# Attention and ternary feed-forward layer on one core: paired products, gate tasks in slots 1, 14 and 16, and the rounded inner values copied by ScalarE

## The chip, the cores and the metric

One core of a Trainium2 chip runs the whole program. The metric is the device time of one execution in microseconds (us), the median of several runs. The engines run their own queues in order and wait for each other by semaphores: TensorE (PE, with its weight loads PEld), VectorE (DVE), ScalarE (ACT), GpSimd (POOL) and SyncE (SP), which issues the transfers.

## What is computed

For each of 16 batches `x` of 512 rows by 256 columns, in fp32:

```python
x = x + attn(layernorm(x))
x = x + ffn(layernorm(x))
# attn: c_q = h W_DQ + b, c_kv = h W_DKV + b; 8 heads of 128 + 32 (a rotary part shared by the heads for the keys)
#   scores = q k^T / sqrt(160); softmax; o = attn v; o W_O + b_O
# ffn: Wq = clip(round(W / (mean|W| + 1e-5)), -1, 1) for W1 (1024 x 256) and W2 (256 x 1024)
#   relu(x Wq1^T + b1) Wq2^T + b2
```

## The kernel before

**Folding.** Queries and keys of a head are never made: the product of their weights is folded into a 32-wide matrix ahead (the gate tasks "G0" and "G1", each for four heads, and "GB" for a row of biases, give from `T2` the keys' rows `gst` and `grow`, through `A1` and `A2`). Values of high accuracy are kept as a rounded part and a remainder (`CQX`, `gst[:, 0]` and `gst[:, 1]`, `yh` and `yl`, `hh` and `hl`), both in fp32r, which TensorE takes at its fast rate.

**Steps and slots.** The program runs steps s = -2 to 17, in each of which several batches are at different stages: the layer norm and the keys of batch s + 2 (`st.a`), the maxima of the scores of batch s + 1 (`st.mx`), softmax and attention of batch s (`st.sm`), output product and first half of the feed-forward part of batch s - 1 (`st.out`), and the second half of batch s - 2 (`st.ffn`). Steps 2 to 13 are complete; a loop runs pairs of them. A step has 32 slots. In each slot TensorE makes one tile of scores (L898, 128 x 512 into one of two banks `bST`), which ScalarE turns into `E` (L542, an exponential), and one tile for the maxima (L910, into one of two banks `bMX`), LEAD = 4 slots ahead, which VectorE reduces (L694). TensorE may write a bank when the exponential or maximum of two tiles before is done.

**Tasks.** Further work is put in slots by tables. `TASKS_A` sets TensorE's tasks of the first kind, all through bank `bGA`: X0 and X1 turn the normalized input, K makes `T2` and `CQX`, G1, G0 and GB the gates, V the values (L949), R the row of maxima. `TASKS_F` sets those of bank `bGF`: O0 and O1 (L968, the output product), T0 and T1 (L974, turns of the second norm's result), H0 to H7 (L980 and L981, the inner values), Y0 to Y3 (L989 and L990, 16 matmuls each). Every task waits until the one before has freed the bank. ScalarE does its part of each task in the same slot behind the exponential, VectorE at the place `V_AT` gives (slot, and 0 or 1 for ahead of or behind the maximum), GpSimd at that of `G_AT`. `S_AT` places the layer norms on ScalarE ("ln a", "ln b" for rows of the first norm, two pieces each). The first norm is a chain: statistics and `vareps` on VectorE, `pow` on GpSimd, `nmr` on VectorE, "ln a" and "ln b" on ScalarE, then X0 on TensorE.

**An inner value.** For H0 to H7 ScalarE computes `hid` (L612, a Relu with a bias), VectorE casts it to `hh` (L781), and GpSimd subtracts to get `hl` (L449, at G_AT's place; VectorE does it in the last steps). Y0 waits for all eight `hl`.

**Sums and products.** The denominators (L872, L874) and the products with the values (L883) run as four tiles of 32 columns at once. A group of four heads fills 16 slots; its products of the four key tiles are made one by one, in slots 5, 9, 13 and 17 (and 21, 25, 29 and 1), its denominators in slot 16 (and 0), when all 16 exponentials and the adds of GpSimd (L469) are done.

**Transfers.** SyncE sends for each group of four heads twelve pieces of `gst` and one of `gscr` (the gate's bias rows, by way of memory) to `KS`. Weights are loaded at the start and prepared on chip in step -1.

Of the kernel before, what the change touches and what calls it, by code (L numbers as in the profile page):

```python
# [5 lines left out]
F32 = mybir.dt.float32  # L6
# [12 lines left out]
TASKS_A = {1: "G1", 3: "V", 9: "X0", 11: "X1", 13: "K", 16: "G0", 18: "GB", 30: "R"}  # L19
TASKS_F = {0: "H4", 2: "H5", 4: "H6", 6: "H7", 8: "O0", 10: "O1", 12: "Y0", 14: "Y1", 16: "Y2", 18: "Y3",  # L20
           20: "T0", 22: "T1", 24: "H0", 26: "H1", 28: "H2", 30: "H3"}
LEAD = 4


V_AT = {"LT1": (1, 0), "rec1": (1, 1), "H4": (2, 0), "back1": (2, 0), "un1": (2, 1), "G1": (3, 0),
        "ln stats a": (3, 1), "H5": (4, 0), "ln stats b": (4, 1), "H6": (6, 0), "ln nmr": (7, 0), "H7": (8, 0),
        "O0": (9, 0), "O1": (11, 0), "ln2 stats": (12, 1), "Y0": (13, 1), "K": (14, 0), "Y1": (15, 0),
        "ln2 nmr": (15, 1), "LT0": (17, 0), "G0": (17, 0), "rec0": (17, 1), "Y2": (17, 1), "back0": (18, 0),
        "un0": (18, 1), "GB": (19, 0), "Y3": (19, 1), "T0": (21, 0), "T1": (23, 0), "H0": (26, 0), "H1": (28, 0),
        "H2": (30, 0), "H3": (31, 1)}  # L30

S_AT = {"ln a": 7, "ln b": 8, "ln2 a": 17, "ln2 b": 18}
G_AT = {"pow": 6, "pow2": 14, "b2": 19, "battn": 29, "H4": 3, "H5": 5, "H6": 7, "H7": 9, "H0": 27, "H1": 29, "H2": 31,
# [28 lines left out]
def layer_kernel(nc, x, W_DQ, b_DQ, W_UQ, b_UQ, W_DKV, b_DKV, W_UK, b_UK, W_UV, b_UV, W_QR, b_QR, W_KR, b_KR,  # L62
# [22 lines left out]
    with ctx:  # L85
# [14 lines left out]
        ones32 = sb("ones32", [P, 32])  # L100
        neghalf = sb("neghalf", [P, NT])
# [44 lines left out]
        ob = sb("ob", [P, 2, D])  # L146
# [3 lines left out]
        w1n = Ef[:, 0:2048].rearrange("p (n d) -> p n d", n=NF)  # L150
        w2n = Ef[:, 2048:4096].rearrange("p (n f) -> p n f", n=KD)
        wo = Ef[:, 4096:6144].rearrange("p (h n) -> p h n", h=H)
        wuq = Ef[0:DC, 6144:7168]
        wuk = Ef[0:DC, 7168:8192]
        Sf = esum[:, :, :].rearrange("p h s -> p (h s)")
        wuv = Sf[0:DC, 0:1024]
        LQ = Sf[:, 1024:1288].rearrange("p (h c) -> p h c", h=H)
        RK = Sf[:, 1288:1544].rearrange("p (h c) -> p h c", h=H)
        uvT = Sf[:, 1544:1800].rearrange("p (h c) -> p h c", h=H)
        X0f = x2[0][:, :, :].rearrange("p t d -> p (t d)")  # L160
        AF = X0f[:, 0:GCOLS]
        buv = X0f[:, 264:520].rearrange("p (h c) -> p h c", h=H)
        bsum = X0f[:, 520:776]
        bkT = X0f[:, 776:784]
        bqk = X0f[:, 784:792]
        ones128 = X0f[:, 792:920]
        gsum = X0f[:, 920:922]
        gcol = X0f[:, 922:924]
        grec = X0f[:, 924:926]
        negmagic = X0f[:, 926:927]  # L170
        X1f = x2[1][:, :, :].rearrange("p t d -> p (t d)")
        wqr = X1f[0:DC, 0:256]
        bot = X1f[:, 256:512]
        brow = X1f[0:H, 512:896].rearrange("h (k p) -> h k p", k=3)
        b1row = X1f[0:H, 896:1024]
        wabs = hid[:, :, :].rearrange("p f s -> p (f s)")
        onehot = un[0:H, :, :].rearrange("k g s -> k (g s)").rearrange("k (h p) -> k h p", h=H)

# [7 lines left out]
        TURN = (U, GF, ST[1], ST[0])  # L186
# [5 lines left out]
        w_f1 = sem("w_f1")  # L192
        w_f2 = sem("w_f2")
# [14 lines left out]
        su_pe = sem("su_pe")  # L208
        su_dve = sem("su_dve")
        su_act = sem("su_act")  # L210
# [39 lines left out]
        o_sent = [sem(f"o_sent{i}") for i in range(2)]  # L250
# [7 lines left out]
        N_QK, N_QR, N_K, N_F2, N_O = 4, 2, 8, 3, 4  # L258
# [72 lines left out]
        def _(sp):  # L331
# [19 lines left out]
            at = loads(w_f1)  # L351
            at(w1n, W1.rearrange("(n p) d -> p n d", p=P))
# [4 lines left out]
            at = loads(w_f2)  # L357
            at(w2n, W2.rearrange("(n p) f -> p n f", p=P))
            at(b1row, b1.rearrange("(n p) -> n p", p=P))
            at(b2row[:, :], b2.rearrange("(a n) -> a n", a=1).broadcast_to([P, D]))  # L360
# [4 lines left out]
            at(bot, b_O.rearrange("(a n) -> a n", a=1).broadcast_to([P, D]))  # L365

# [11 lines left out]
            def send(st, t):  # L378
                sp.wait_ge(y_free, (st.s - 2) * NT + t + 1)
                sp.dma_start(out[bass.ds(st.s - 2, 1), t * P:(t + 1) * P, :].rearrange("a p d -> p (a d)"),  # L380
                             ob[:, t % 2, :]).then_inc(o_sent[t % 2], 16)

            def step(st):
# [5 lines left out]
                if st.mx:  # L389
                    p = 1 - st.par  # L390

                    sp.wait_ge(ga_free, a_index(st, "G1") + 1)
                    sp.dma_start(CQS[p][0:3 * DC, :].bitcast(F32), CQX[p][0:3 * DC, :].bitcast(F32)).then_inc(cqs_in, 16)
                    sp.wait_ge(g_sent, (s + 2) * 16)
                    key_rows(p, 1)
                    keys(p, 1)
                if st.ffn:
                    send(st, 0)
                    send(st, 1)
                if st.a:  # L400

                    sp.wait_ge(ga_free, a_index(st, "G0") + 1)
                    keys(st.par, 0)
                if st.ffn:
                    send(st, 2)
# [5 lines left out]
                if st.ffn:  # L411
                    send(st, 3)
                if st.sm:
                    if not st.full and s == 0:
                        sp.wait_ge(su_act, 12)
                        sp.wait_ge(su_dve, 7)
                        sp.wait_ge(su_pe, 12)
                        sp.wait_ge(aw_done, 1)
# [4 lines left out]
                if st.a:  # L423
                    sp.wait_ge(g_sent, (s + 3) * 16)
                    key_rows(st.par, 0)
            steps(sp, step)
            for i in range(2):
                sp.wait_ge(o_sent[i], 8 * NB * NT + 16)

        @block.gpsimd  # L430
        def _(pool):
# [5 lines left out]
            g.memset(ones128, 1.0).then_inc(cst, 1)  # L437
            g.memset(neghalf[:, :], -0.5).then_inc(o_sent[1], 16)
            g.memset(ones32[:, :], 1.0).then_inc(o_sent[0], 16)
            g.memset(negmagic, -MAGIC).then_inc(cst, 1)  # L440
# [3 lines left out]
            pool.wait_ge(cst, 6)  # L444
# [6 lines left out]
            def step(st):  # L451
                s = st.s
                for n in range(SLOTS):
                    if st.a and n == G_AT["pow"]:
# [19 lines left out]
                    if st.sm and n == G_AT["battn"]:  # L474
                        pool.wait_ge(xr_in, (s + 1) * 16)
                        g.tensor_tensor(x2[st.par][:, :, :], x2[st.par][:, :, :],
                                        battn[:, None, :].broadcast_to([P, NT, D]), ALU.add).then_inc(xb_done, 1)
# [7 lines left out]
        def _(act):  # L485
# [12 lines left out]
            def abs_sum(j):  # L498
                act.wait_ge((w_f1, w_f2)[j], 16 * (1, N_F2)[j])
                wait(act, su_act, j)  # L500
# [3 lines left out]
            def other_weights(n):  # L504
                if n == 0:
                    abs_sum(0)
                if n == 4:
                    abs_sum(1)
# [511 lines left out]
```

## Time and profile before

| | before |
|---|---|
| median of 3 runs | 1065.94 us (1063.87 to 1066.99) |
| the profiled execution, its own time | 1064.33 us |
| its span in the trace | 1062.1 us |
| TensorE busy | 943.7 us, 89% |
| VectorE busy | 714.9 us, 67% |
| GpSimd busy | 587.2 us, 55% |
| ScalarE busy | 545.7 us, 51% |
| a steady step (499.5 to 559.8) | 60.3 us |

Busy times are averages over stages with different limits. What a change is worth is read from the stage in which it lies: which wait ends last there. Matmuls overlap, so a time between two starts is the price of one, not its duration.

### The profile page before, as it was taken

Reading aid. Unit: us, or ns where it says so; the run is one execution under the profiler, and the core shown is the slowest. Engines: PE = TensorE matmul, PEld = TensorE weight load, DVE = VectorE, ACT = ScalarE, POOL = GpSimd, SP = SyncE. Lnnn points to the kernel's source line nnn. Section 1 sums busy time; section 2 is a strip of 40 time slices with the busy share of each in tenths; the row PEclk is TensorE's granted clock in tenths of the full one; section 3 lists DMA queues with packets and bytes.
Section 4 is the critical chain, followed back from the end, with each engine's and each line's share of the span. In section 5 each row is a group of like instructions: output and inputs, shape, how many; then the busy total and the mean of one; then the engine's idle time right before and its main releaser. Section 6 shows DMA issues by size and latency. Waiting matters only on the chain.

```text
span 1062.1 us, 17255 instructions
## 1 busy us (share of the span) xinstructions
PE 943.7 (89%) x5034; PEld 566.4 (53%) x5034; DVE 714.9 (67%) x1361; ACT 545.7 (51%) x966; POOL 587.2 (55%) x450
## 2 busy tenths in 40 slices
PE   4487899899999989899998989999998989999897
PEld 2154344565656555465555555565655646564566
DVE  2366658767677676867677676767777676764364
ACT  2234446555555555646465555555465555646432
POOL 1003535737486674737576573747576473759550
PEclk9988989999999999999999999999999999999998
DMA  7212212112021213112131312202121311110100
GB/s 180 74 43 63 72 38 72 39 44 77 25 78 48 81 38 86 44 34 76 28 82 43 86 38 66 64 25 77 37 82 38 91 38 46 56 47 2 40 14 27
DMA packets 51927, 59.39 MB, mean 56 GB/s; under 512 B 9920, under 2 KB 37376, under 8 KB 51808
## 3 DMA queue, kind: packets, MB, share of 16 engines
q1 hardware_dynamic: 51872, 58.80, 20.4%
q14 instruction: 39, 0.32, 0.1%
q8 instruction: 16, 0.26, 0.1%
HBM read 21.28 MB, written 8.91 MB: 28 GB/s over the span
## 4 chain that ended last, share of the span: by engine, by line
PE 66%; DVE 16%; issue 6%; ACT 5%; SPq 2%; DMA 2%; POOL 1%; DVEq 0%; ACTq 0%; POOLq 0%
PE bMX L910 9%; PE bST L898 9%; PE bU L883 9%; PE bGF L989 5%; PE bGF L990 5%; PE bGF L980 4%; DVE shift L694 4%; PE bGF L981 3%; PE bL L872 3%; PE bGA L939 3%; PE bL L874 3%; PE bGF L968 3%; DVE hh L781 2%; SPq L371 2%; ACT xln L547 2%
## 5 line engine op out<-in xcount | busy, mean ns | idle before, releaser
L694 DVE TENSOR_REDUCE shift<-bMX 128x1 fp32r<-128x512 f32 x512 | 346.9, 687 | 179.1 <-PE bMX L910 176.0
L542 ACT ACTIVATE E<-bST 128x512 f32<-128x512 f32 x512 | 295.5, 595 | 282.5 <-PE bST L898 271.2
L910 PE MATMUL bMX<-KS,CQX 98*128 98x512 f32 x512 | 232.0, 457 | 35.9 <-DVE shift L694 21.2
L469 POOL TENSOR_TENSOR esum<-E 128x512 f32<-128x512 f32 x128 | 162.9, 1285 | 129.3 <-ACT E L542 127.6
L898 PE MATMUL bST<-CQS,KS 106*128 106x512 f32 x512 | 229.3, 450 | 0.0
L898 PEld LDWEIGHTS bST<-CQS,KS 106*128 106x128 f32 x512 | 97.5, 191 | 147.8 <-issue 70.5
L469 POOL TENSOR_TENSOR esum<-esum,E 128x512 f32<-128x512 f32 x128 | 163.5, 1289 | 22.5 <-ACT E L542 22.5
L449 POOL TENSOR_TENSOR hl<-hid,hh 128x512 fp32r<-128x512 f32 x116 | 152.9, 1328 | 22.3 <-DVE hh L781 22.3
L910 PEld LDWEIGHTS bMX<-KS,CQX 98*128 98x128 f32 x512 | 100.1, 197 | 85.8 <-DVE shift L694 50.6
L472 POOL TENSOR_TENSOR x<-x,b2row 128x1024 f32<-128x1024 f32 x16 | 38.3, 2395 | 191.4 <-ACT yln L555 191.4
L883 PE MATMUL bU<-E,V 128*32 128x512 f32 x1024 | 139.8, 618 | 0.0
L989 PE MATMUL bGF<-w2T,hh 128*128 128x256 f32 x464 | 116.4, 288 | 6.5 <-POOL hl L449 3.3
L612 ACT ACTIVATE hid<-bGF,b1col 128x512 f32<-128x512 f32 x119 | 81.9, 689 | 72.9 <-PE bGF L981 72.8
L990 PE MATMUL bGF<-w2T,hl 128*128 128x256 f32 x464 | 115.9, 287 | 0.0
L781 DVE CAST hh<-hid 128x512 fp32r<-128x512 f32 x128 | 99.5, 777 | 15.0 <-ACT hid L612 15.0
L980 PE MATMUL bGF<-yh,w1T 128*128 128x512 f32 x238 | 98.2, 413 | 12.0 <-DVE yl L778 10.4
L989 PEld LDWEIGHTS bGF<-w2T,hh 128*128 128x128 f32 x464 | 90.4, 195 | 9.3 <-issue 7.7
L981 PE MATMUL bGF<-yl,w1T 128*128 128x512 f32 x238 | 93.9, 395 | 0.0
L990 PEld LDWEIGHTS bGF<-w2T,hl 128*128 128x128 f32 x464 | 90.6, 195 | 2.3
L738 DVE STREAM_TRANSPOSE un<-bL 128x512 f32<-128x512 f32 x32 | 23.0, 718 | 60.6 <-PE bL L874 60.6
L980 PEld LDWEIGHTS bGF<-yh,w1T 128*128 128x128 f32 x238 | 44.9, 189 | 34.8 <-DVE yl L778 14.4
L968 PE MATMUL bGF<-M,un 128*128 128x256 f32 x248 | 59.6, 383 | 1.9 <-DVE un L748 1.6
(157 smaller groups left out, 1076.3 us busy)
## 6 DMA issues: line engine op xcount, KB each, us to landing
KS<-gst SPq DMA_DIRECT2D x384, 64.0 KB
xln<-in_L_attn_h_t SPq DMA_DIRECT2D x16, 512.0 KB, 4.2
x<-in_L_attn_h_t SPq DMA_DIRECT2D x16, 512.0 KB, 3.7
out<-ob SPq DMA_DIRECT2D x64, 128.0 KB, 1.7
CQS<-CQX SPq DMA_DIRECT2D x16, 192.0 KB, 2.5
E<-in_L_ffn_W SPq DMA_DIRECT2D x2, 1024.0 KB, 6.0
E<-in_L_attn_W_O SPq DMA_DIRECT2D x1, 1024.0 KB
gscr<-grow SPq DMA_DIRECT2D x16, 32.0 KB
```

The lines of the kernel that those rows point to most:

```text
L449: g.tensor_tensor(hl[:, f, :], hid[:, f % 4, :], hh[:, f, :], ALU.subtract).then_inc(hl_done, 1)
L469: g.tensor_tensor(esum[:, j, :], first, E[:, kt, j, :], ALU.add).then_inc(es_done, 1)
L542: a.activation(E[:, kt, j, :], ST[n % 2][:, :], ACT.Exp, scale=SCALE).then_inc(e_done, 1)
L694: v.reduce_max(shift[p][:, t, KM + head:KM + head + 1], MX[m % 2][:, :], AX.X).then_inc(mx_done, 1)
L781: v.tensor_copy(hh[:, i, :], hid[:, i % 4, :]).then_inc(hh_done, 1)
L883: last = mm(U[j * DC:(j + 1) * DC, :], V[p][:, kt, :], E[:, kt, j, :], start=(kt == 0), stop=(kt == NT - 1))
L898: mm(ST[n % 2][:, :], KS[st.par][:, gr * G + j, kt * P:(kt + 1) * P], CQS[st.par][:, :], start=True, stop=True).then_inc(st_full, 1)
L910: mm(MX[m % 2][:, :], CQX[p][:, t * P:(t + 1) * P], KS[p][0:KM, head, :], start=True, stop=True).then_inc(mx_full, 1)
L980: mm(bk[:, :], w1T[:, k, f], yh[:, k, :], start=(k == 0), stop=False)
L981: last = mm(bk[:, :], w1T[:, k, f], yl[:, k, :], start=False, stop=(k == KD - 1))
L989: mm(bk[:, 0:D], hh[:, f, q], w2T[:, f, :], start=(f == 0), stop=False)
L990: last = mm(bk[:, 0:D], hl[:, f, q], w2T[:, f, :], start=False, stop=(f == NF - 1))
```

## The change

The tables put the tasks anew: G1 stays in slot 1; GB goes from slot 18 to 14, ahead of G0 in 16; V from 3 to 4, X0, X1 and K one slot earlier, R from 30 to 29. H4 to H7 move from slots 0, 2, 4, 6 to 2, 4, 6, 8, and O, Y, T and H0 to H3 move with them. T0, T1 and H0 stand in slots 21, 22 and 23, one behind the other. LEAD is 5. The products of a group are made in pairs. `A2` has 128 rows, the upper 64 of zeros. ScalarE makes `hh` right behind `hid` and waits for `hid` first; VectorE's cast is gone. W1 and W2 are loaded in step -1 into other tensors and quantized in step 0, the products of the output weights stay in step -1. The output has four buffers and four semaphores. GpSimd's addition of the attention bias moves from slot 29 to slot 1 of the next step.

```diff
-TASKS_A = {1: "G1", 3: "V", 9: "X0", 11: "X1", 13: "K", 16: "G0", 18: "GB", 30: "R"}
+TASKS_A = {1: "G1", 4: "V", 8: "X0", 10: "X1", 12: "K", 14: "GB", 16: "G0", 29: "R"}
...
-LEAD = 4
+LEAD = 5
...
-S_AT = {"ln a": 7, "ln b": 8, "ln2 a": 17, "ln2 b": 18}
...
+S_AT = {"ln a": 6, "ln b": 7, "ln2 a": 17, "ln2 b": 18}
...
+            g.memset(A2[0:W, :].bitcast(F32), 0.0).then_inc(o_sent[3], 16)
...
                     a.activation(hid[:, i % 4, :], bk[:, :], ACT.Relu, bias=b1col[:, i:i + 1]).then_inc(h_free, 1)
+                    act.wait_ge(h_free, b * NF + i + 1)
+                    a.activation(hh[:, i, :], hid[:, i % 4, :], ACT.Copy).then_inc(hh_done, 1)
...
-                    dve.wait_ge(h_free, b * NF + i + 1)
-                    v.tensor_copy(hh[:, i, :], hid[:, i % 4, :]).then_inc(hh_done, 1)
...
                     if n == 0 and st.out:
                         sums(s - 1, 1)
+                        product(s - 1, 1 - st.par, 1, 2)
+                        product(s - 1, 1 - st.par, 1, 3)
                     if n == 16 and st.sm:
                         sums(s, 0)
-                    if n == 1 and st.out:
-                        product(s - 1, 1 - st.par, 1, NT - 1)
-                    if n >= 5 and n % 4 == 1 and st.sm:
-                        product(s, st.par, (n - 5) // 16, (n - 5) // 4 % NT)
+                        product(s, st.par, 0, 2)
+                        product(s, st.par, 0, 3)
+                    if n in (8, 24) and st.sm:
+                        product(s, st.par, n // 16, 0)
+                        product(s, st.par, n // 16, 1)
...
-                    last = mm(GA[:, :], A2[W:2 * W, c:c + P], T2[W:2 * W, :], start=False, stop=True)
+                    last = mm(GA[:, :], A2[:, c:c + P], T2[:, :], start=False, stop=True)
```

TensorE in slots 16 and 17 of a loop step, before. L872 and L874 are the sums, L883 a product, L898 the scores and L910 the tile for the maxima; L256 and the like set registers for the waits.

```order
L868 ISA
L869 REGISTER_ALU
L872 MATMUL bL<-esum,ones 32x512 x4
L874 MATMUL bL<-E,ones 32x512 x4
L256 REGISTER_ALU
L898 MATMUL bST<-CQS,KS 128x512
L256 REGISTER_ALU
L910 MATMUL bMX<-KS,CQX 128x512
L879 REGISTER_ALU
L883 MATMUL bU<-E,V 32x512 x4
L256 REGISTER_ALU
L898 MATMUL bST<-CQS,KS 128x512
```

The same place in the kernel after (L894 and L896 are the sums, L905 the products, L920 the scores, L932 the tile for the maxima):

```order
L890 ISA
L891 REGISTER_ALU
L894 MATMUL bL<-esum,ones 32x512 x4
L896 MATMUL bL<-E,ones 32x512 x4
L901 REGISTER_ALU
L905 MATMUL bU<-E,V 32x512 x4
L901 REGISTER_ALU
L905 MATMUL bU<-E,V 32x512 x4
L260 REGISTER_ALU
L920 MATMUL bST<-CQS,KS 128x512
```

The products of two key tiles stand directly behind the sums, with no tile of scores between them.

ScalarE in slots 5 to 8 of a loop step, before: exponentials (L542), the Relu of H7 in slot 6 and the two pieces of each norm half (L547).

```order
L541 REGISTER_ALU
L542 ACTIVATE E<-bST 128x512
L541 REGISTER_ALU
L542 ACTIVATE E<-bST 128x512
L609 REGISTER_ALU
L256 REGISTER_ALU
L612 ACTIVATE hid<-bGF,b1col 128x512
L541 REGISTER_ALU
L542 ACTIVATE E<-bST 128x512
L545 REGISTER_ALU
L547 ACTIVATE xln<-xln,nmr,rstd 128x256 x2
```

ScalarE in slots 6 and 7, after (L547 is now the exponential, L552 the norm, L619 the Relu of H6 and L621 the copy):

```order
L547 ACTIVATE E<-bST 128x512
L550 REGISTER_ALU
L552 ACTIVATE xln<-xln,nmr,rstd 128x256 x2
L616 REGISTER_ALU
L260 REGISTER_ALU
L619 ACTIVATE hid<-bGF,b1col 128x512
L620 REGISTER_ALU
L621 ACTIVATE hh<-hid 128x512
L546 REGISTER_ALU
L547 ACTIVATE E<-bST 128x512
L552 ACTIVATE xln<-xln,nmr,rstd 128x256 x2
```

Between the two halves of the norm now stand a Relu and a copy that waits for it.

VectorE in slots 12 to 14, after (L794 is its part of O1, L711 a maximum, L773 and L775 that of K, L685 the second norm's statistics):

```order
L773 SCALAR_TENSOR_TENSOR T<-bGA,bkc,T 64x512
L775 SCALAR_TENSOR_TENSOR CQX<-bGA,bkc,CQX 32x512
L791 REGISTER_ALU
L794 TENSOR_TENSOR x_1<-bGF,x_1 128x512
L710 REGISTER_ALU
L711 TENSOR_REDUCE shift<-bMX 128x1
L741 REGISTER_ALU
L685 BN_STATS stats<-x_1 128x6 x4
```

The statistics stood ahead of K before, and stand behind it and O1 now; Y0's and GB's parts follow.

## Rows read from the trace of the kernel before

**Rows 1.** The page's first part: busy us, share, instructions.

```profile
PE 943.7 (89%) x5034; PEld 566.4 (53%) x5034; DVE 714.9 (67%) x1361; ACT 545.7 (51%) x966; POOL 587.2 (55%) x450
```

**Rows 2.** Stretches: us, then PE, PEld, DVE, ACT, POOL busy, clock, DMA.

```profile
47.50:91.30 43.80, 34.60 (x140) 20.58 (x140) 31.57 (x56) 18.07 (x31) 1.01 (x1) 0.88 0.21 55
499.50:559.80 60.30, 56.01 (x306) 33.84 (x306) 43.71 (x83) 33.17 (x60) 37.52 (x28) 1.00 0.21 57
```

**Rows 3.** Timeline of TensorE, slots 16 to 18: start, us, engine, line, [idle before].

```profile
527.77 1.06 PE L872 MATMUL bL<-esum,ones 128*32 128x512 f32 x8
528.66 1.04 PE L874 MATMUL bL<-E,ones 128*32 128x512 f32 x8
529.63 0.50 PE L898 MATMUL bST<-CQS,KS 106*128 106x512 f32 x1
529.97 0.40 PE L910 MATMUL bMX<-KS,CQX 98*128 98x512 f32 x1
530.30 1.06 PE L883 MATMUL bU<-E,V 128*32 128x512 f32 x8
531.29 0.50 PE L898 MATMUL bST<-CQS,KS 106*128 106x512 f32 x1
531.63 0.39 PE L945 MATMUL bGA<-T,A 128*128 128x512 f32 x1
...
532.71 0.28 PE L989 MATMUL bGF<-w2T,hh 128*128 128x256 f32 x1
```

**Rows 4.** Timeline of TensorE, a steady step: stalls, K, T1 and H0.

```profile
506.46 0.50 PE L910 MATMUL bMX<-KS,CQX 98*128 98x512 f32 x1 [1.05 <-DVE shift L694]
...
510.82 0.66 PE L934 MATMUL bGA<-ident,xln 128*128 128x128 f32 x4 [0.96 <-ACT xln L547]
...
518.45 1.88 PE L939 MATMUL bGA<-xT,wk 128*128 128x512 f32 x4
...
539.00 0.60 PE L974 MATMUL bGF<-ident,yln 128*128 128x128 f32 x4
...
541.11 0.47 PE L980 MATMUL bGF<-yh,w1T 128*128 128x512 f32 x1 [0.57 <-DVE yl L778]
541.42 0.40 PE L981 MATMUL bGF<-yl,w1T 128*128 128x512 f32 x1
541.65 0.40 PE L980 MATMUL bGF<-yh,w1T 128*128 128x512 f32 x1
```

**Rows 5.** Timeline of ScalarE, the same step: norm, Relu, exponentials.

```profile
508.21 1.09 ACT L547 ACTIVATE xln<-xln,nmr,rstd 128x256 f32<-128x256 f32 x2 [1.74 <-DVE nmr L682]
...
545.47 0.69 ACT L612 ACTIVATE hid<-bGF,b1col 128x512 f32<-128x512 f32 x1 [0.66 <-PE bGF L981]
546.05 1.08 ACT L542 ACTIVATE E<-bST 128x512 f32<-128x512 f32 x2
```

**Rows 6.** Timeline of VectorE, the same step.

```profile
507.26 0.91 DVE L682 SCALAR_TENSOR_TENSOR nmr<-mv,rstd 128x4 f32<-128x4 f32 x1
...
517.25 1.40 DVE L668 BATCH_NORM_STATS2 stats<-x 128x6 f32<-128x256 f32 x4
...
522.55 0.74 DVE L756 SCALAR_TENSOR_TENSOR CQX<-bGA,bkc,CQX 32x512 fp32r<-32x512 f32 x1
```

**Rows 7.** Timeline of GpSimd, the same step.

```profile
505.89 1.02 POOL L456 TENSOR_TENSOR rstd<-vareps,neghalf 128x4 f32<-128x4 f32 x1
506.89 2.50 POOL L469 TENSOR_TENSOR esum<-E 128x512 f32<-128x512 f32 x2
```

**Rows 8.** Groups by line: operation, count, busy us, mean ns, idle before.

```profile
L781 DVE CAST hh<-hid 128x512 fp32r<-128x512 f32 x128 | 99.5, 777 | 15.0 <-ACT hid L612 15.0
...
L606 ACT ACTIVATE yh<-bGF 128x512 fp32r<-128x512 f32 x30 | 17.9, 598 | 13.0 <-PE bGF L974 11.9
```

**Rows 9.** Stretches of TensorE in step 15: busy, granted clock.

```profile
984.00:987.00 3.00, 0.70 (x3) 0.91 0.00 0
987.00:990.00 3.00, 3.00 (x16) 0.52 0.00 0
```

## What was predicted, before the change was run

> **What bounds the kernel now.** I read the page first: TensorE is busy for 943.7 of 1062.1 us and ScalarE for 545.7 [rows 1]. A view by stretches then gives the shape. The steady steps 2 to 13 repeat to 0.1 us; one of them (499.5 to 559.8) has TensorE busy 56.0 us, VectorE 43.7, GpSimd 37.5 and ScalarE 33.2 [rows 2], so 12 steps of 60.3 us are 724 us of the span. A step has 32 slots of about 1.9 us. In the timeline a stall shows as an idle time in brackets. Six such stalls, of which three stand in [rows 4], sum to 4.3 us a step; since back-to-back 512-column matmuls start 0.23 us apart but last 0.40, each costs about 0.2 more, so 5.6 us. The other 54.7 us are matmuls at their pitch. TensorE is the bound on average; whether it stays so is a question of single slots, since it may run only two slots ahead of ScalarE's exponentials (two ST banks) and two ahead of VectorE's maxima.
>
> **What the change saves on TensorE.** The products run in four 32-column tiles, all other large matmuls in the whole array. A product alone goes: MX 529.97, product 530.30, ST 531.29, next 531.63. Against a pitch of 0.23 that is 0.10 to go in, 0.99, 0.11 to come out. Two groups behind each other (sums, 527.77, 528.66, ST 529.63) cost 0.89 and 0.97 [rows 3]. So each avoided switch saves 0.10 + 0.11 + 0.09 = 0.30 us. Before there are 10 stretches of tiles in a step (2 sums, 8 products), after 4: 6 x 0.30 = **1.8 us a step**. The second matmul of a gate task used 64 rows, now 128 with zeros. G0 or GB now costs 1.08 us from 531.63 to 532.71 with one MX in it [rows 3]; at the common pitch it would be 0.70. Saved: 0.38 x 3 = **1.1 us**. Bounds: 0 (the gaps come from elsewhere) to 0.4 each. I take the full value: the same gap stands around every narrow matmul. The two add to 2.9 us a step, 35 us in 12 steps, were TensorE's queue never held up.
>
> The Trainium skill (TensorEngine Tiling (Array Packing), Key Properties) says that changing the tiling mode drains TensorE. The gaps of [rows 3] agree with it, and by that rule the sum would be the same 1.8 us.
>
> **What goes to ScalarE.** Eight casts a step leave VectorE (128 in all, mean 0.777 us, 99.5 us) [rows 8] and become ScalarE copies that wait for the activation just before them. The nearest ScalarE row, a 512-column copy into the rounded type, takes 0.598 us [rows 8]; activations in a row start 0.49 to 0.58 us apart [rows 5]. With its own wait, which takes the overlap of 0.1 away, a copy adds 0.6 to 0.7 us; I take 0.65, so 5.2 us a step. ScalarE rises to 38 of 60 us, which looks harmless. It is not, since the copies fall where ScalarE is already full, and ahead of exponentials.
>
> **Slots 25 to 0** (t = 0 is ST25; lags: ST to exponential 0.43, start of an H task to its Relu 1.2). H1 starts at 0.6, Relu 1.8 to 2.5, copy to 3.1, exponentials 26 and 27 to 4.1. H2 starts at 2.5; its Relu 4.0 to 4.7, copy 5.3, exponentials 28 and 29 to 6.3, the copy of task R to 6.8. H3's Relu ends at 7.4, copy 8.1, exponential 30 at 8.6 and 31 at 9.1. ST0 waits for exponential 30, the sums for 31, so they start at 9.1; TensorE has only 7.1 us of work there. New wait: **2.0 us**. Before, the same slots show none.
>
> **Slots 0 to 8.** Sums and two products fill 9.1 to 12.8, and ScalarE idles for lack of scores. Then up to X0 it has E1 to E7, gst, V, three Relus, three copies and four quarters of the layer norm: 7 x 0.5 + 0.6 + 0.25 + 2.1 + 2.0 + 2.1 (1.09 for two quarters [rows 5]), about 10.5 us with gaps, to 23.5. TensorE has 7.5, to 20.3. By that alone X0 comes 3.2 us late. The norm makes it worse. GpSimd's pow stands behind E4, an esum add and H4's remainder; E4 ends at 17.8, two adds of 1.25 us and pow's 1.02 [rows 7] end at 21.4. VectorE's nmr took 0.91 us for four columns, since it ended only with GpSimd's add (507.26 + 0.91 = 508.17; the first of the two adds from 506.89 ends at 508.13) [rows 6, 7]. So nmr ends near 22.7, and "ln a", H6's Relu and copy, E7 and "ln b" follow in this order on ScalarE: xln is done at 26.6. TensorE waits in two pieces (slot 6, then X0), **6.3 us**, where before the stalls at V, 506.46 (1.05), 507.40 and 510.82 (0.96) [rows 4] were 3.9 us by the same count.
>
> **Slots 9 to 24.** K at slot 12 and GB at 14 are closer than K at 13 and G0 at 16: K started at 518.45 [rows 4] and VectorE gave its bank back at 522.55 + 0.74 = 523.29 [rows 6], 4.9 us; TensorE has now 4.4 us of work between: 0.5 wait. G0 at 16 needs VectorE's GB, which is queued behind O1, a maximum, the second norm's statistics (1.40 us and 0.65 behind it [rows 6]), another maximum and Y0: 1.5 wait. Y2 and T0, one slot behind the task that frees their bank: 0.4. T1 and H0 now follow one slot behind; a T task takes 2.1 us round (539.00 to 541.11 [rows 4]) and the slot has 0.9 to 1.0: 1.1 + 1.2, before 0.8. Together **4.7 us**, where before there were 1.7.
>
> **Sum for a step:** 54.7 - 2.9 = 51.8 of matmuls; waits 2.0 + 6.3 + 4.7 = 13.0; 64.8 us, against 60.3: +4.5. Twelve steps: +54. These idle times are also long enough for the clock: after 2.30 us of idle before 986.66 the granted clock was 0.52 of full, that is the 1.2 GHz level, for about 3 us [rows 9]. Once in three steps, 1.5 us lost: +0.5 a step, +6.
>
> The ends of the program. Step -1 took 43.8 us with VectorE busy 31.6 [rows 2]; the quantizing of W1 and W2 (about 5 us of VectorE, 4 of them on the path, and 16 turns in the half clock) goes to step 0, where TensorE and ScalarE have room, and the keys' rows no longer wait for a round trip through memory. Against this, 12 key transfers of 0.6 us now have ten slots to arrive. I take -7 (bounds -14 to +2). Steps 14 and 15 keep the H waits without the first norm: +4. In the last batches nothing else fills ScalarE, and a copy of 0.6 behind each of 12 Relus stands against a cast less on VectorE: +2 at most 7. Output buffers and new places of transfers: nothing, they lie on SyncE whose transfers land slots ahead; were a key group late it would cost 1 to 3 us once a step.
>
> Sum: 1064.3 (the profiled execution, 1.6 below the median) + 54 + 6 - 7 + 4 + 2 = 1123; I say **1122 us**.
>
> The Trainium skill (Perfetto Trace Analysis, Optimizing Scalar/DVE Operations) advises moving work from VectorE to ScalarE when VectorE is saturated, since a fast VectorE mode is quicker otherwise. By its reading this cast should stay, as VectorE is not saturated here; the trace agrees, with 43.7 of 60.3 us. The Trainium skill (SBUF — State Buffer, SBUF: two separate sides) says GpSimd and VectorE's two-port forms lock each other out for a whole instruction; the 0.91 us nmr agrees, and by that rule removing the casts helps GpSimd.
>
> **Rivals.** (1) Faster: the waits are not there because TensorE's queue keeps its lead. This needs ScalarE to be idle when the H groups come, as its 33 of 60 us suggest, and casts that blocked GpSimd to have been what held the norm. Then -2.9 x 12, -7, with 1 us a step of waits given back: about 1030. Decides if a copy adds under 0.2 us to the exponential behind it. Against: one engine runs both in order. (2) Half: only the ScalarE chain holds (X0 3.2 late rather than 6.3) and VectorE's order in slots 14 to 16 costs nothing: -4.6 a step, so the step is as long as before, 1064 to 1080. (3) The clock falls in every step around X0: about 5 us at the 1.2 GHz level with H7 and the product pair in it, 2.3 us lost a step: 1145. For: 3 us of idle, as [rows 9]. Against: the sums and products ahead are dense.
>
> **How the numbers follow.** Forecast 0.60, from 1090 to 1140; rival 3 0.15; rival 2 0.14; rival 1 0.11. About 0.3% is what a measurement tells from no change. Faster is rival 1 and a little of 2: 0.13; same is a part of rival 2: 0.05; slower 0.82. The range leaves out rival 1: 1070 to 1155.
>
> **What would show it.** In the profile after: steps of 64 to 66 us; copies of 0.6 us on ScalarE; an idle before the sums of slot 0 released by an exponential, before X0 by xln, before G0 by VectorE's grow; four tile stretches a step with 0.89 us per group; gate matmuls 0.23 apart. Wrong if steps are near 57 (rival 1), or if X0 waits under 1 us.

## The result, and the profile after

| | before | after |
|---|---|---|
| median | 1064.90 us (1063.73 to 1066.99, 4 runs) | 1185.33 us (1184.62 to 1187.20, 4 runs) |
| ratio, 95% interval | | 1.1131, 1.1107 to 1.1156 |
| the profiled execution's span | 1062.1 us | 1182.8 us |
| mean granted clock of TensorE | 0.96 to 0.98 | 0.91 to 0.92 |
| mean steady step | 60.4 us | 68.3 us |

The changed kernel is 120 us slower, 63 us beyond the forecast and 30 us beyond the upper end of the range. Medians and ratios here and below go by executions in the faster of two states that a program is seen in; of the changed kernels only `a_cast_on_dve` had one outside it (1173.60 us), and that is the one with the profile. The page's first part, to be set beside [rows 1]:

```profile
PE 963.5 (81%) x5036; PEld 593.6 (50%) x5036; DVE 630.7 (53%) x1235; ACT 613.5 (52%) x1096; POOL 575.4 (49%) x452
```

VectorE lost 84 us of work, ScalarE gained 68, and TensorE, which goes into tiles in four stretches a step instead of ten and has no slow matmul in a gate now, is busy for 20 us more. A busy time that rises with less work is a first sign of a lower clock (a part of it is that a matmul behind a wait lasts longer, 0.50 us where one in a row lasts 0.40). The mean step comes from one matmul of each step, the one with `selc` in task V: its first and last start in a window, before (10 steps) and after (8 steps), give 603.7 / 10 = 60.4 and 546.3 / 8 = 68.3 us.

```profile
L949 PE MATMUL bGA<-selc,T x44: 262/263/283, 258.2 to 861.9; 128*128 128x32 f32 x44
```

```profile
L976 PE MATMUL bGA<-selc,T x36: 262/263/284, 281.7 to 828.0; 128*128 128x32 f32 x36
```

**The steps after.** Stretches as in [rows 2]: step 1, two steady steps in a row, and the stretches behind X0 and at the sums in the second of them.

```profile
145.70:212.50 66.80, 55.33 (x230) 28.05 (x230) 36.33 (x72) 32.50 (x59) 31.73 (x24) 0.80 0.16 44
564.50:631.70 67.20, 56.13 (x306) 35.57 (x306) 38.24 (x75) 37.56 (x69) 36.59 (x29) 0.96 0.19 51
631.70:701.10 69.40, 58.32 (x306) 35.87 (x306) 38.16 (x75) 37.66 (x69) 36.72 (x29) 0.92 0.18 49
632.00:637.00 5.00, 4.71 (x17) 2.64 (x21) 0.69 (x1) 2.63 (x5) 3.12 (x3) 0.50 0.00 0
682.00:685.00 3.00, 3.00 (x14) 0.87 (x18) 0.69 (x1) 1.01 (x2) 3.00 (x2) 0.56 0.00 0
```

Steps of 67.2 and 69.4 us alternate. In each, TensorE falls to half speed (the 1.2 GHz level) for about 5 us behind X0, and in every second one again for over 3 us at the sums. Neither VectorE nor ScalarE is near full: 38 us of work each in 67 us.

**TensorE's waits after.** The timeline of the step from one X0 to the next, only its stalls and the blocks of tiles, to be set beside [rows 3, 4]:

```profile
568.23 2.65 PE L905 MATMUL bU<-E,V 128*32 128x512 f32 x16
...
579.66 0.50 PE L972 MATMUL bGA<-T,A 128*128 128x512 f32 x1 [0.35 <-DVE CQX L775]
...
584.51 0.50 PE L972 MATMUL bGA<-T,A 128*128 128x512 f32 x1 [1.24 <-DVE grow L780]
...
587.15 1.90 PE L905 MATMUL bU<-E,V 128*32 128x512 f32 x16
588.98 0.50 PE L920 MATMUL bST<-CQS,KS 106*128 106x512 f32 x1
...
599.77 0.66 PE L1001 MATMUL bGF<-ident,yln 128*128 128x128 f32 x4 [0.94 <-DVE yl L797]
...
601.93 0.47 PE L1007 MATMUL bGF<-yh,w1T 128*128 128x512 f32 x1 [1.03 <-DVE yl L797]
...
614.20 0.50 PE L920 MATMUL bST<-CQS,KS 106*128 106x512 f32 x1 [1.69 <-ACT E L547]
...
618.78 0.40 PE L972 MATMUL bGA<-T,A 128*128 128x512 f32 x1
619.02 0.40 PE L973 MATMUL bGA<-T,A 128*128 128x512 f32 x1
619.25 0.39 PE L932 MATMUL bMX<-KS,CQX 98*128 98x512 f32 x1
...
625.61 0.50 PE L932 MATMUL bMX<-KS,CQX 98*128 98x512 f32 x1 [1.20 <-DVE shift L711]
...
632.29 1.11 PE L961 MATMUL bGA<-ident,xln 128*128 128x128 f32 x4 [4.54 <-ACT xln L552]
```

The forecast followed each slot of a step in order of time; this is called the walk from here on. What the change was to save is there: a pair of products costs 1.83 us (587.15 to 588.98), and the gate's two matmuls and the next follow 0.24 and 0.23 apart. Every wait that the walk named is there too (those at Y2 and T0, forecast 0.4 together, only as gaps of 0.2). The seven idle times in brackets sum to 11.0 us; with 0.2 for each, as in the forecast, 12.4 us a step.

**Around X0 and ahead of the sums.** ScalarE's timeline in slots 29 to 31 and at the norm, to be set beside [rows 5]:

```profile
612.32 0.69 ACT L619 ACTIVATE hid<-bGF,b1col 128x512 f32<-128x512 f32 x1
613.04 0.63 ACT L621 ACTIVATE hh<-hid 128x512 fp32r<-128x512 f32 x1
613.57 1.07 ACT L547 ACTIVATE E<-bST 128x512 f32<-128x512 f32 x2
...
628.45 1.09 ACT L552 ACTIVATE xln<-xln,nmr,rstd 128x256 f32<-128x256 f32 x2 [2.31 <-DVE nmr L699]
```

VectorE and GpSimd ahead of that norm, to be set beside [rows 6, 7]:

```profile
627.13 2.49 POOL L476 TENSOR_TENSOR esum<-E 128x512 f32<-128x512 f32 x2
627.18 1.23 DVE L699 SCALAR_TENSOR_TENSOR nmr<-mv,rstd 128x4 f32<-128x4 f32 x1 [1.02 <-POOL rstd L463]
```

The group of the copy, to be set beside [rows 8]:

```profile
L621 ACT ACTIVATE hh<-hid 128x512 fp32r<-128x512 f32 x128 | 80.7, 631 | 4.1
```

A copy takes 0.63 us between the Relu and the exponentials. The four-column nmr took 1.23 us while GpSimd's first add ran (half of the 2.49 us of two adds, so from 627.13 to about 628.38), and ended 0.03 us behind it. ScalarE sat idle for it for 2.31 us, and TensorE behind both for 4.54 us.

### The profile page after: what moved, and what is told of

The parts are those of the page before. It is cut to its first block, busy times and chain, and to the rows that moved or that the text cites. A ratio compares the mean times of both kernels' runs of the same rounds, so it can differ in the third digit from the quotient of the medians.

```text
span 1182.8 us, 17257 instructions
## 1 busy us (share of the span) xinstructions
PE 963.5 (81%) x5036; PEld 593.6 (50%) x5036; DVE 630.7 (53%) x1235; ACT 613.5 (52%) x1096; POOL 575.4 (49%) x452
## 4 chain that ended last, share of the span: by engine, by line
PE 55%; ACT 15%; DVE 13%; issue 11%; POOL 3%; SPq 1%; ACTq 1%; DMA 1%; DVEq 0%; POOLq 0%
PE bU L905 11%; PE bST L920 6%; PE bMX L932 5%; ACT E L547 5%; PE bGF L1016 4%; ACT hid L619 4%; PE bGF L1017 4%; PE bL L894 3%; PE bGF L1007 3%; PE bL L896 3%; PE bGF L1008 3%; PE bGA L966 2%; ACT xln L552 2%; PE bGA L961 2%; PE bGF L995 2%
## 5 line engine op out<-in xcount | busy, mean ns | idle before, releaser
L711 DVE TENSOR_REDUCE shift<-bMX 128x1 fp32r<-128x512 f32 x512 | 342.3, 686 | 301.1 <-PE bMX L932 299.2
L547 ACT ACTIVATE E<-bST 128x512 f32<-128x512 f32 x512 | 287.0, 591 | 298.9 <-PE bST L920 290.9
L932 PE MATMUL bMX<-KS,CQX 98*128 98x512 f32 x512 | 233.0, 460 | 33.8 <-DVE shift L711 18.9
L920 PE MATMUL bST<-CQS,KS 106*128 106x512 f32 x512 | 226.7, 446 | 27.2 <-ACT E L547 27.0
L920 PEld LDWEIGHTS bST<-CQS,KS 106*128 106x128 f32 x512 | 98.6, 193 | 117.0 <-ACT E L547 54.8
L452 POOL TENSOR_TENSOR hl<-hid,hh 128x512 fp32r<-128x512 f32 x116 | 146.8, 1275 | 0.0
L905 PE MATMUL bU<-E,V 128*32 128x512 f32 x1024 | 140.2, 670 | 0.0
L932 PEld LDWEIGHTS bMX<-KS,CQX 98*128 98x128 f32 x512 | 104.2, 204 | 67.1 <-DVE shift L711 37.1
L619 ACT ACTIVATE hid<-bGF,b1col 128x512 f32<-128x512 f32 x119 | 81.7, 686 | 71.5 <-PE bGF L1008 70.4
L1007 PE MATMUL bGF<-yh,w1T 128*128 128x512 f32 x238 | 104.2, 438 | 17.8 <-DVE yl L797 17.0
L1008 PE MATMUL bGF<-yl,w1T 128*128 128x512 f32 x238 | 100.3, 421 | 0.0
L621 ACT ACTIVATE hh<-hid 128x512 fp32r<-128x512 f32 x128 | 80.7, 631 | 4.1
L961 PE MATMUL bGA<-ident,xln 128*128 128x128 f32 x128 | 27.9, 357 | 66.6 <-ACT xln L552 65.9
L905 PEld LDWEIGHTS bU<-E,V 128*32 128x32 f32 x1024 | 33.6, 124 | 90.3 <-issue 88.0
L1007 PEld LDWEIGHTS bGF<-yh,w1T 128*128 128x128 f32 x238 | 48.8, 205 | 39.8 <-DVE yl L797 21.7
```

What stands on the lines that cost most here:

```text
L452: g.tensor_tensor(hl[:, f, :], hid[:, f % 4, :], hh[:, f, :], ALU.subtract).then_inc(hl_done, 1)
L547: a.activation(E[:, kt, j, :], ST[n % 2][:, :], ACT.Exp, scale=SCALE).then_inc(e_done, 1)
L619: a.activation(hid[:, i % 4, :], bk[:, :], ACT.Relu, bias=b1col[:, i:i + 1]).then_inc(h_free, 1)
L711: v.reduce_max(shift[p][:, t, KM + head:KM + head + 1], MX[m % 2][:, :], AX.X).then_inc(mx_done, 1)
L905: last = mm(U[j * DC:(j + 1) * DC, :], V[p][:, kt, :], E[:, kt, j, :], start=(kt == 0), stop=(kt == NT - 1))
L920: mm(ST[n % 2][:, :], KS[st.par][:, gr * G + j, kt * P:(kt + 1) * P], CQS[st.par][:, :], start=True, stop=True).then_inc(st_full, 1)
```

## The experiments

The walk gave 64.8 us a step, and the step took 68.3. Theory: the walk is right, and the missing 3.5 us are the granted clock, which falls behind the waits. In a diff, `...` stands between places. A second question was what each part of the change brings about, since a sum of waits doesn't say who made them. Each run's ratio is against the kernel before.

**ScalarE's copy undone.** In the kernel after, VectorE casts again.

```diff
-                    act.wait_ge(h_free, b * NF + i + 1)
-                    a.activation(hh[:, i, :], hid[:, i % 4, :], ACT.Copy).then_inc(hh_done, 1)
...
+                    dve.wait_ge(h_free, b * NF + i + 1)
+                    v.tensor_copy(hh[:, i, :], hid[:, i % 4, :]).then_inc(hh_done, 1)
```

> The kernel after, with the cast of the inner values back on VectorE at the places its table still names, everything else as in the kernel after. Theory 1 (ScalarE's copies hold up exponentials and the norm, and the waits let the clock fall): the wait before the sums of slot 0 (1.69 us) goes, X0 comes 1 to 3 us earlier, the clock falls in fewer steps; a step of 68.3 us becomes 62 to 64, the time 1100 to 1130. Rival (the new table of places alone makes the waits: GB and G0, T0, T1 and H0 one behind the other, the norm's chain): the step stays above 66 us and the time above 1155.

Measured: 1159.70 us (1153.04 to 1165.73, 3 runs), ratio 1.0889 (1.0829 to 1.0949). The copy accounts for about 26 us of 120 (with a spread of 12), far less than the theory's 55 to 85: the rival, that the step stays above 66 us and the time above 1155, held. In the profiled execution (1173.60 us) X0 and one steady step read:

```profile
560.62 1.12 PE L961 MATMUL bGA<-ident,xln 128*128 128x128 f32 x4 [1.79 <-ACT xln L552]
```

```profile
551.20:619.50 68.30, 59.96 (x308) 36.74 (x307) 43.04 (x84) 32.67 (x60) 37.35 (x28) 0.90 0.18 50
```

X0's wait fell from 4.54 to 1.79 us, but tiles for the maxima now wait 1.7 and 0.9 us, since VectorE hasn't read the bank that TensorE wants. The idle times of this step sum to 8.2 us in place of 11.0, and yet it took 68.3: the granted clock was 0.90 in it, where the kernel after had 0.96 and 0.92. Where the faster executions gained isn't shown.

**The copy alone.** The kernel before, with that edit the other way round.

> The kernel before with one edit: the rounded inner value is a ScalarE copy behind the Relu, the cast on VectorE is gone; places, pairs and gates as before. Theory 1: each copy delays what is behind it on ScalarE by 0.65 us; in slots 24 to 0 the single products between the H tasks hide it, in slots 1 to 9 two of them stand ahead of the norm's scaling, so X0 comes 1 to 2.5 us later: 1085 to 1110. Rival (the copy is harmless by itself, ScalarE is busy 33 of 60 us): within 5 us of 1065, or faster since GpSimd is no longer blocked by casts.

Measured: 1099.60 us, ratio 1.0334 (1.0305 to 1.0363), within the theory's range. Taken alone, on tables made for the other division of work, the copy costs 35 us. TensorE's X0 shows where; in [rows 4] it waited 0.96 us:

```profile
525.02 1.12 PE L934 MATMUL bGA<-ident,xln 128*128 128x128 f32 x4 [3.31 <-ACT xln L547]
```

Two steady steps, one at full clock and one with half speed behind X0:

```profile
765.90:827.00 61.10, 55.76 (x306) 33.83 (x306) 37.67 (x75) 37.77 (x68) 36.90 (x28) 1.00 0.21 56
639.60:703.20 63.60, 58.27 (x306) 35.11 (x306) 37.68 (x75) 37.76 (x68) 36.90 (x28) 0.95 0.20 54
```

At full clock the copy costs 0.8 us a step (61.1, before 60.3), for two waits of the maxima went while X0's grew. Ten of twelve steady steps took 62.6 to 63.8 us. So most of the 35 us is half speed, and it falls behind the longer wait at X0.

The Trainium skill (Perfetto Trace Analysis, Optimizing Scalar/DVE Operations) says that offloading work to ScalarE may make sense when VectorE is saturated. VectorE was not, at 44 of 60 us in [rows 2], and the move costs time on either kernel.

**Pairs and wide gates alone.** The kernel before with the products in pairs and 128 rows of `A2`, its own tables and cast.

> The kernel before with the two savings on TensorE alone: products in pairs (slots 0, 8, 16 and 24) and the second gate matmul over 128 rows. Theory 1: these are worth 2.9 us a step where TensorE is the bound: 1064 - 35 in the steady steps and some 5 in the others, 1022 to 1035, with a loss of up to 1 us a step where longer bursts of products leave ScalarE without scores. Rival (the pairs themselves make the waits, since 3.7 us without a tile of scores starve ScalarE and VectorE): 1060 or more.

Measured: 1124.09 us, ratio 1.0548 (1.0517 to 1.0578). The theory missed by 90 us with the wrong sign, and its rival, 1060 or more because the pairs make waits, held: the two edits that take work off the busiest engine cost 58 us. So they had to be taken apart.

**Pairs alone.**

```diff
                     if n == 0 and st.out:
                         sums(s - 1, 1)
+                        product(s - 1, 1 - st.par, 1, 2)
+                        product(s - 1, 1 - st.par, 1, 3)
                     if n == 16 and st.sm:
                         sums(s, 0)
-                    if n == 1 and st.out:
-                        product(s - 1, 1 - st.par, 1, NT - 1)
-                    if n >= 5 and n % 4 == 1 and st.sm:
-                        product(s, st.par, (n - 5) // 16, (n - 5) // 4 % NT)
+                        product(s, st.par, 0, 2)
+                        product(s, st.par, 0, 3)
+                    if n in (8, 24) and st.sm:
+                        product(s, st.par, n // 16, 0)
+                        product(s, st.par, n // 16, 1)
```

> The kernel before with the products in pairs (slots 0, 8, 16, 24), nothing else; the gate matmul stays at 64 rows. With both edits the time was 1124. Theory 2 (pairs cluster TensorE's work: the tiles between come too fast for VectorE's maxima and casts, TensorE waits there and the clock falls): the pairs carry all of the loss and more, 1120 to 1145. Rival (the gate matmuls over 128 rows are what costs): 1030 to 1050.

Measured: 1140.09 us, ratio 1.0707 (1.0674 to 1.0740), as the second theory had it. TensorE's timeline of one step has eleven waits where before there were six; the largest:

```profile
521.70 0.50 PE L910 MATMUL bMX<-KS,CQX 98*128 98x512 f32 x1 [1.64 <-DVE shift L694]
...
533.50 0.62 PE L952 MATMUL bGA<-selc,T 128*128 128x32 f32 x4 [2.05 <-DVE gst L766]
...
537.71 0.50 PE L910 MATMUL bMX<-KS,CQX 98*128 98x512 f32 x1 [1.16 <-DVE shift L694]
```

and the stretch behind the first of them ran near half speed:

```profile
522.00:525.00 3.00, 3.00 (x13) 1.08 (x15) 2.30 (x3) 0.69 (x1) 2.64 (x3) 0.59 0.01 3
```

A steady step at full clock and the next, with half speed in it:

```profile
533.50:597.90 64.40, 55.06 (x306) 34.77 (x306) 46.74 (x83) 32.67 (x59) 37.52 (x28) 1.00 0.20 53
597.90:666.60 68.70, 59.49 (x307) 36.51 (x307) 46.80 (x83) 32.55 (x59) 37.48 (x28) 0.93 0.18 50
```

So the pairs cost 4.1 us a step by their waits, what they save taken off (64.4, before 60.3), and 4.3 more in each step in which the clock falls.

**Wide gates alone.** The upper rows of `A2` are set to zero at the start, as in the kernel after; these lines aren't shown.

```diff
-                    last = mm(GA[:, :], A2[W:2 * W, c:c + P], T2[W:2 * W, :], start=False, stop=True)
+                    last = mm(GA[:, :], A2[:, c:c + P], T2[:, :], start=False, stop=True)
```

> The kernel before with the second gate matmul over 128 rows, nothing else. Theory 2: up to 1.1 us a step is saved where TensorE is the bound, less in slot 1, which is followed by a wait for VectorE: 1048 to 1060. Rival (the gaps are not from the narrow matmul, or other waits take all): 1062 to 1067.

Measured: 1048.39 us (1047.87 to 1048.93), ratio 0.9848 (0.9828 to 0.9868), 16.5 us faster than before and within the theory's range; its step is 59.2 us, 1.14 less. This part of the change is a gain by itself.

**Single products in the kernel after.** The pairs edit undone, all else as after.

> The kernel after with the products one by one in slots 1, 5, 9 and so on, as before; everything else as after, the ScalarE copies too. Theory 2: TensorE has 1.8 us more work in a step, but it lies in slots where it waited; X0 comes no later, the clock falls less: 1140 to 1175. Rival (TensorE's own work still counts in full): 1200 to 1225.

Measured: 1124.51 us, ratio 1.0567 (1.0544 to 1.0590): undoing the pairs gives back 61 us, more than any other part; the time is 15 us below the theory's range. X0 still waits for the norm as long, so this wait isn't the pairs' doing:

```profile
535.35 0.66 PE L958 MATMUL bGA<-ident,xln 128*128 128x128 f32 x4 [4.56 <-ACT xln L552]
```

**The clock, one place.** The kernel after with 18 more matmuls, read by nobody, ahead of X0's wait, so that TensorE works where it idled.

```diff
                     if task == "X0":
+                        if st.full:
+                            for _ in range(18):
+                                mm(GA[:, :], A1[:, 0:P], T2[:, :], start=True, stop=True)
                         pe.wait_ge(xln_done, st.s + 3)
```

> The kernel after with 18 extra matmuls of 512 columns in each steady step, made into the bank of X0 while TensorE waits for the normalized input (they are overwritten by X0; nothing reads them). They fill the idle time of 4.5 us and take none of it away. Theory 1 (half the loss that was not forecast is the clock at its 1.2 GHz level after this idle time): X0, H7 and the pair behind it run at full clock, 3.8 us instead of 5.8; 2 us a step, 12 steps: 1155 to 1168. Rival (the clock level costs nothing because other waits follow): 1180 to 1190.

Measured: 1182.88 us (1169.74 to 1186.99, 5 runs), ratio 1.1126 (1.1093 to 1.1160): no change, where 17 to 30 us were expected; the rival's range held the median. In the profiled execution, the quickest of them, five steady steps took 65.0 to 65.1 us and the others 68.2 to 68.3. A step of the second kind, X0 first and then stretches behind H0 and at the sums:

```profile
551.63 0.66 PE L964 MATMUL bGA<-ident,xln 128*128 128x128 f32 x4 [0.38 <-ACT xln L552]
```

```profile
587.00:590.00 3.00, 3.00 (x13) 1.22 (x15) 0.69 (x1) 1.80 (x3) 0.59 (x2) 0.50 0.67 226
602.00:605.00 3.00, 3.00 (x24) 0.66 (x20) 0.55 (x1) 0.59 (x1) 1.68 (x1) 0.67 0.01 3
```

Of X0's idle time 0.38 us are left and the clock holds there. It falls behind T1 and H0 instead (0.94 and 1.03 us idle, 2 us apart), and at the sums. The fall had moved.

**The clock, all places.** 43 such matmuls in a step, ahead of slot 0's and slot 6's waits, X0, G0, T1 and H0.

> The kernel after with extra matmuls in all six waits of a steady step (before ST0, MX of slot 6, X0, G0, T1 and H0; 43 of 512 columns in all, into the bank of the sums while it is free, overwritten later, read by nobody). They take no wait away. With fillers at X0 alone, steps without a fall of the clock took 65.0 us, the others 68.2, and the runs lay from 1170 to 1187. Theory (the clock accounts for 3.3 us of a steady step of 68.3): all steady steps take 65 us, the time is 1140 to 1152. Rival (the fall does not follow from these waits): 1165 or more.

Measured: 1149.05 us (1147.71 to 1150.28), ratio 1.0790 (1.0771 to 1.0809): 36 us faster than after, with more work, and within the theory's range. Nine steps from first to last V, and one of them:

```profile
L989 PE MATMUL bGA<-selc,T x40: 262/263/284, 277.2 to 863.5; 128*128 128x32 f32 x40
```

```profile
537.60:602.70 65.10, 64.02 (x351) 42.54 (x350) 38.19 (x76) 37.63 (x68) 36.87 (x28) 1.00 0.19 53
```

586.3 / 9 = 65.1 us a step, at a granted clock of 1.00. This is the step without half speed, and the walk had 64.8. So 68.3 - 65.1 = 3.2 us a step are the clock's.

**Single products and cast together.** The kernel after without pairs and without copy: the new places of the tasks, LEAD, loads and wide gates remain.

> The kernel after with its products one by one again and with VectorE's cast in place of ScalarE's copy; the new places of the tasks, LEAD, the loads and the wide gates stay. Theory (pairs and copy each cost mostly by themselves): undoing the copy alone gave back 23 us, undoing the pairs 61 us; both 84, so 1101 us, and 1085 to 1110 as idles go that let the clock fall. What then stands above the 1048 us of the kernel before with wide gates is the new places of the tasks: about 50 us, 3 to 4 us in each step. Rival (the places cost nothing by themselves, they only take part in what pairs and copy do): 1045 to 1070.

Measured: 1104.72 us, ratio 1.0377 (1.0360 to 1.0394), within 7 us of what the two parts give when undone one by one (1185 - 26 - 61 = 1098), and in the theory's range. It stands 56 us above the kernel before with wide gates, and this is the price of the new places (with LEAD, the loads and the output buffers, which weren't tried apart, so which of them costs it stays open). One of its waits, 0.97 us in the kernel before with wide gates:

```profile
523.31 0.66 PE L958 MATMUL bGA<-ident,xln 128*128 128x128 f32 x4 [2.84 <-ACT xln L552]
```

**One product moved by one slot.** How can pairs cost 61 us? The kernel before with wide gates, and only the last product of each group behind the sums, not one slot later.

```diff
                     if n == 0 and st.out:
                         sums(s - 1, 1)
+                        product(s - 1, 1 - st.par, 1, 3)
                     if n == 16 and st.sm:
                         sums(s, 0)
-                    if n == 1 and st.out:
-                        product(s - 1, 1 - st.par, 1, NT - 1)
-                    if n >= 5 and n % 4 == 1 and st.sm:
+                        product(s, st.par, 0, 3)
+                    if n >= 5 and n % 4 == 1 and n != 17 and st.sm:
                         product(s, st.par, (n - 5) // 16, (n - 5) // 4 % NT)
```

> The kernel before with wide gates (1048 us alone), and only the last product of each group moved, from slots 1 and 17 to directly behind the sums of slots 0 and 16. Two stretches of tiles fewer in a step: by the switches alone 0.6 us a step, 8 us in 13 steps, 1040. Theory of clusters (TensorE's work at one place starves the slots between): the product moves by one slot only, so nearly nothing is taken from the slots between; 1038 to 1046. Rival (any block of tiles this long, about 2.9 us, delays VectorE's maxima behind it and is lost again): 1050 to 1065.

Measured: 1076.68 us (1075.73 to 1077.02), ratio 1.0109 (1.0092 to 1.0126): 28 us lost against wide gates alone, where the theory of starved slots gave a small gain. Its rival had the direction, and was short by 12 us. The smallest of the edits, it shows best what a moved product does. TensorE and VectorE behind the sums of slot 0:

```profile
563.50 1.04 PE L884 MATMUL bU<-E,V 128*32 128x512 f32 x8
563.75 0.72 DVE L739 STREAM_TRANSPOSE un<-bL 128x512 f32<-128x512 f32 x1 [0.75 <-PE bL L875]
...
565.70 0.69 DVE L695 TENSOR_REDUCE shift<-bMX 128x1 fp32r<-128x512 f32 x1 [1.23 <-PE bMX L911]
...
567.94 0.67 DVE L749 TENSOR_TENSOR un<-bU,un 128x512 f32<-128x512 f32 x1
568.54 0.73 DVE L767 SCALAR_TENSOR_TENSOR gst<-bGA,bG,gst 128x512 fp32r<-128x512 f32 x1
...
569.33 0.62 PE L950 MATMUL bGA<-selc,T 128*128 128x32 f32 x4 [2.03 <-DVE gst L767]
```

The same maximum and V with wide gates alone:

```profile
548.00 0.69 DVE L695 TENSOR_REDUCE shift<-bMX 128x1 fp32r<-128x512 f32 x1 [0.38 <-PE bMX L911]
...
551.67 0.62 PE L950 MATMUL bGA<-selc,T 128*128 128x32 f32 x4 [0.85 <-DVE gst L767]
```

The product now stands ahead of the scores and of the tile for the maxima, so VectorE, which has eight instructions to do between the sums and V (two transposes, the reciprocal, a cast, two maxima, un and gst), sits idle for 1.23 us in place of 0.38 and goes on with that chain later. Then it is TensorE that runs out of work: V waits 2.03 us, 0.85 with wide gates alone. X0's wait rises from 0.97 to 1.66 us, and small ones are added. The clock falls behind V's wait in some steps. Such a stretch, then a step at full clock and the one behind it:

```profile
506.00:509.00 3.00, 3.00 (x10) 2.52 (x10) 1.78 (x4) 0.88 (x2) 0.59 (x1) 0.50 0.42 115
445.30:505.70 60.40, 54.44 (x306) 34.23 (x306) 43.65 (x83) 32.83 (x59) 37.41 (x28) 1.00 0.21 57
505.70:569.30 63.60, 57.44 (x306) 36.20 (x306) 44.45 (x83) 32.85 (x59) 37.57 (x28) 0.95 0.19 54
```

The average step is 61.5 us. At full clock it is 60.4, 1.2 us more than with wide gates alone, or 14 us in 12 steps. So about half of the 28 us is the waits, and most of the other half is half speed behind them.

**Two products moved.** The third too, from slots 13 and 29.

> As the run before it, and the third product of each group too is moved behind the sums, from slots 13 and 29; the first two stay in 5, 9, 21 and 25. By the switches alone 1.2 us a step are saved, 16 us: 1032. Theory of clusters: slots 10 to 15 and 26 to 31 then have no product, six slots of TensorE work of about 0.95 us each against 1.1 to 1.35 that VectorE or ScalarE want, two such stretches in a step: 1.5 to 3 us of waits a step less what is saved, and some of the clock: 1050 to 1080. Rival (only the first two products, missing between the tasks of slots 0 to 8, made the loss): 1030 to 1042.

Measured: 1081.90 us (1081.08 to 1086.50), ratio 1.0170 (1.0148 to 1.0192): 5 us more. The first product behind the sums does most of the harm. The time is 2 us above the range of the theory of starved slots, but the run before it shows that starving isn't needed for most of it. Full pairs on this kernel cost 76 us (1124 - 1048), so some 42 of them come with the pairs in slots 8 and 24, and for these no run tells the two theories apart.

**VectorE's chain shortened.** If V's wait is the length of VectorE's chain behind the sums, reordering that chain must change it.

```diff
-V_AT = {"LT1": (1, 0), "rec1": (1, 1), "H4": (2, 0), "back1": (2, 0), "un1": (2, 1), "G1": (3, 0),
+V_AT = {"LT1": (1, 0), "rec1": (1, 1), "H4": (2, 0), "back1": (2, 0), "G1": (2, 1), "un1": (3, 0),
```

> The kernel before with wide gates, and VectorE makes G1's part (gst, 0.74 us) ahead of its scaling of the product (un, 0.68 us), not behind it. In the trace with wide gates alone V waits 0.85 to 0.90 us for gst, which starts only when the maximum ahead of un is done, 0.6 us before. Theory (the wait is the length of VectorE's chain after the sums, so whatever stands in it sets TensorE's idle time): V's wait falls by 0.6 us to about 0.3, and 12 steps bring 7 us: 1041, between 1038 and 1045. Rival (the next bound, the bank of the maxima behind V, takes the gain at once, since VectorE has the same work): 1046 to 1050.

Measured: 1038.87 us (1035.59 to 1041.63), ratio 0.9764 (0.9745 to 0.9783), 2.4% faster than the kernel before and the quickest of all, as the theory had it. V's wait is 0.30 us now, and the step 58.6. This shows that the chain's length sets V's wait; the clock had no part in it, as in neither of the two profiles does it fall in a steady step:

```profile
544.38 0.62 PE L950 MATMUL bGA<-selc,T 128*128 128x32 f32 x4 [0.30 <-DVE gst L767]
```

## Why the prediction was wrong

**The sign and the walk.** Slower was right, and so were the waits. Forecast and measured, per step, in us of idle time with what the restart costs: slots 25 to 0, 2.0 and 1.9 (ST25 to the sums 9.1 forecast, 9.5 measured: 605.36 to 614.87); slots 0 to 8, 6.3 and 6.1 in the two pieces named (sums to X0 17.5 and 17.4); slots 9 to 24, 4.7 and 4.4. The copy was put at 0.65 us and takes 0.63. All told 64.8 forecast, 65.1 where half speed was kept away.

**Wide gates**: 1.1 us a step forecast, 1.14 measured, alone on the kernel before.

**Pairs.** The matmuls themselves save what was said (0.30 for each switch avoided; the pair costs 1.83). But the prediction entered them as a gain, and the places and the copy as the loss. The runs turn this round. From wide gates alone, 1048 us: the new places +56, the copy +20, the pairs +61, and that is 1185. The pairs save 22 us (1.8 in 12 steps) and cost 61 all told, so the waits and the half speed that they bring are worth some 83, nearly four times the saving. The sum didn't suffer, because the walk was made with pairs in place; the reasons did, and no bound put on a saving went below nothing.

**The clock: the step that failed.** "Once in three steps, 1.5 us lost: +0.5 a step, +6". Measured: at X0 in every step and at the sums in every second, 3.2 us a step, some 38 us in 12 steps. That is 32 of the 63 us missed. X0's fall costs 2.1 of it in every step and that at the sums 2.2 in every second (steps of 67.2 and 69.4 against 65.1). The one place that [rows 9] showed was at the program's end and was taken as rare. Rival 3 had the place and the price right (X0, 5 us, 2.3 lost) and got a chance of 0.15; even it stopped at one place. With 6.3 us of idle forecast in two pieces up to X0, 3 of them right ahead of it by rival 3's own words, and half speed already seen behind 2.30 us in [rows 9], it should have been the forecast.

**The ends of the program, the second miss.** Start -7 forecast; from the first keys to the end of step 1 it came out at +15. Steps -1 and 0 nearly cancelled (42.5 and 55.7 us, before 43.8 and 53.7), and step 1 took 66.8 where it had taken 52.4 us. That step has three quarters of a steady one's matmuls (230 of 306) but waits of nearly the same sum (11.7 us, with 11.0), and a clock of 0.80, before 0.93: it was left out of the sum. Steps behind 13 cost about 11 us, forecast 6. These two make another 27 us, and the walk's 0.3 us a step the last 4.

**Tests that were named ahead.** Steps of 64 to 66 us: no. The three idle times by their releasers, copies of 0.6 us, four tile stretches, gates 0.23 apart: all seen.

## What to carry to other kernels

Where two engines hand work back and forth through two banks, an instruction of the bound engine does two things: it takes time, and it covers a round trip. Before gathering such instructions to save their switches, ask which wait each of them covers, and which engine gets its work later because they now stand first; one product moved by one slot cost 28 us of 1048. And once a walk lengthens TensorE's waits, price half speed at each of them, in every step, the first included: here it was nearly half of what the moved product cost, and most of what the copy cost alone. To tell the two apart, compare steps at full clock with each other.

## What the runs showed of the hardware

**The clock's fall moves.** Filling the longest idle time alone (4.5 us) gained nothing in the median; in the profiled execution the fall went, in seven of twelve steps, to two idle times of about 1 us that lie 2 us apart, where the clock had held before. Only filling all six places gave back 36 us. How much idle time it takes can't be read from these runs.

**An engine at 57% can still set the time.** VectorE is busy for 38 us of 67 and TensorE waits for it five times a step. The Trainium skill (Perfetto Trace Analysis, Optimizing Scalar/DVE Operations) speaks of engines that aren't saturated and yet cause bubbles on others, and proposes to break their instructions up. What helped here was their order: putting one 0.74 us instruction ahead of another of 0.68 brought 9.5 us.

**Small instructions pay for GpSimd's long ones.** nmr, four columns, took 1.23 us during an add, 0.91 in [rows 6].
